# Reordering the stages of an eight-image wavelet, attention and convolution kernel

### What does this kernel compute?

```python
n = _gn(x)
ll, lh, hl, hh = _dwt_haar(n)
filt = relu(_conv(concat([lh, hl], 1), w_high1, groups=2, pad=1))
filt = relu(_conv(filt, w_high2))
qkv = _conv(_conv(ll, w_qkv), w_dwconv, groups=3 * C, pad=1)
v = qkv[:, 2 * C:] * filt + qkv[:, 2 * C:]
# 8x8 windows: queries from ll rolled by 4, values from v not rolled; 4 heads of 8 channels
qn = q / maximum(norm(q, axis=-2), 1e-12)
attn = softmax((einsum('bhdn,bhdm->bhnm', qn, qn) + bias) * temperature)
out = einsum('bhdm,bhnm->bhdn', vv, attn)
out = _conv(roll(window_reverse(out), (SHIFT, SHIFT), (2, 3)), w_proj)
yh = relu(_conv(concat([lh, hl, hh], 1), w_highout, groups=3, pad=1))
y = x + _idwt_haar(out, *split(yh, 3))
```

### What was edited?

The order of TensorE's tiles changes: the lh and hl convolutions come after the second h1 pair, and filt_1 stands before the last pair; the mean tile of the next image runs in the middle of the first h1 pair. Four of the six high-band evictions go from ScalarE to VectorE (take_high), and the copy of vt_1 goes from VectorE to ScalarE, after the second exponential. ScalarE's four small activations of log and exponential are grouped, so that one pair of table loads serves an image. The sums buffer has four chunks and is transformed in place, and the normalisation of chunks 2 and 3 is spread among the exponentials. Five of the twenty fills are issued by GpSimd. x is loaded two images ahead, behind the stores and before the fills in SyncE's order. In the set-up, image 0 is loaded in eight chunks of columns, each with its semaphore, its statistics come first on VectorE, and the scaling and splitting of the weights moves from ScalarE and GpSimd to VectorE among the chunks of the Haar transform. Left out below are semaphore declarations, views, step counts, and the removed lines of the functions that are printed above. The helper fill issues the five DMAs of one quarter of the fills (part 0 for high parts, 1 for low parts) on the engine that it is given, bands_of names the bands within one chunk of sums, and placing gives the two views of one copy into values.

```diff
-BANK_OF = {"ss_0": 0, "ss_1": 1, "v_0": 2, "hh_0": 3, "proj_0": 6, "proj_1": 7, "h1_0": 4, "h1_1": 5, "mean": 6,
-           "v_1": 0, "hh_1": 1, "var": 7, "lh_0": 2, "hl_0": 3, "filt_0": 6, "h1_2": 4, "h1_3": 5, "lh_1": 0, "hl_1": 1,
-           "filt_1": 7, "vt_0": 6, "vt_1": 7}
+BANK_OF = {"ss_0": 0, "ss_1": 1, "v_0": 2, "hh_0": 3, "proj_0": 6, "proj_1": 7, "mean": 6, "h1_0": 4, "h1_1": 5,
+           "var": 7, "v_1": 0, "hh_1": 1, "filt_0": 6, "h1_2": 4, "h1_3": 5, "lh_0": 2, "hl_0": 3, "filt_1": 7, "lh_1": 0,
+           "hl_1": 1, "vt_0": 6, "vt_1": 7}
...
-        sums = sb("sums", [P, 2, 2, 2 * CR, HW])
-        lows = sb("lows", [P, 2, 2, CR, HW])
+        sums = sb("sums", [P, CH, 2, 2 * CR, HW])
...
-        squares = sb("squares", [P, QPIX])
...
+        squares = h1[:, :, :].rearrange("p a b -> p (a b)")
...
-        FILL_DMAS = 4 * len(PIECES)
+        FILL_DMAS = 3 * len(PIECES)
+        FILL_LOW_DMAS = len(PIECES)
...
+            def fill_low(img, prev):
+                if prev is not None:
+                    wait_tile(pool, prev, "hl_1")
+                pool.wait_ge(lowed, CH * (img.i + 1))
+                need(pool, idle_step, img.i)
+                pool.tensor_tensor(idle[:, 1:2], eps[:, :], eps[:, :], ALU.add).then_inc(idle_step, 1)
+                fill(pool, 1, 0, filled_low)
...
-            low_parts(FIRST)
             then(pool.memset(values[:, :, :, :, :], 0.0))
             assert step[0] == POOL_STEPS, step[0]
+            low_parts(FIRST)
+            pool.wait_ge(dve_cleared, 3)
+            fill_low(FIRST, None)
...
+                    fill_low(nxt, img)
...
-            for q in range(NQ):
-                load(FIRST, q)
+            for c in range(XQ // RUN):
+                load_first(c)
...
             sp.wait_ge(normed, CH)
+            for half in range(2):
+                fill(sp, 0, half, filled)
             sp.wait_ge(lowed, CH)
-            for part in range(2):
-                for half in range(2):
-                    fill(part, half)
+            fill(sp, 1, 1, filled)
             sp.wait_ge(w_turned, 1)
...
-                    if during is not None:
-                        wait_tile(sp, during, ("hh_1", "hl_0", "h1_3", "hl_1")[q])
+                    if during is not None and q > 0:
+                        wait_tile(sp, during, ("h1_3", "hl_0", "filt_1")[q - 1])
                     store(img, q)
-            def fills(img, prev):
+            def next_fills(img, prev):
                 wait_tile(sp, prev, "hl_1")
                 sp.wait_ge(normed, CH * (img.i + 1))
                 for half in range(2):
-                    fill(0, half)
+                    fill(sp, 0, half, filled)
                 sp.wait_ge(lowed, CH * (img.i + 1))
-                for half in range(2):
-                    fill(1, half)
+                fill(sp, 1, 1, filled)
             def step_image(img, nxt, prev):
                 if prev is not None:
-                    fills(img, prev)
-                if nxt is not None:
-                    need(sp, stored[nxt.place], 16 * X_DMAS * nxt.trip)
+                    store_spread(prev, img)
+                after = IMAGES[img.i + 2] if img.i + 2 < B else None
+                if after is not None:
+                    need(sp, stored[after.place], 16 * X_DMAS * after.trip)
                     for q in range(NQ):
-                        if prev is not None:
-                            sp.wait_ge(scored, UNITS * prev.i + 2 * q + 2)
-                        load(nxt, q)
-                if prev is None:
-                    sp.wait_ge(bias_ready, 1)
-                    sp.dma_start(bias_parts[N:P, :], bias_low[:, :]).then_inc(bias_low_loaded, 16)
-                else:
-                    store_spread(prev, img)
+                        if q > 0:
+                            sp.wait_ge(scored, UNITS * img.i + (0, 1, 2, 4)[q])
+                        load(after, q)
+                if nxt is not None:
+                    next_fills(nxt, img)
+            for q in range(NQ):
+                load(IMAGES[1], q)
+            sp.wait_ge(bias_ready, 1)
+            sp.dma_start(bias_parts[N:P, :], bias_low[:, :]).then_inc(bias_low_loaded, 16)
             over_images(step_image)
...
+            def norm_low_low(img, c):
+                act.wait_ge(split, CH * img.i + (c + 1))
+                rows = slice(CR * c, CR * c + CR)
+                low_low_raw, _, _ = bands_of(c)
+                nc.scalar.activation(low_low_rows[:, rows, :], low_low_raw, ACT.Identity,
+                                     scale=scale[:, :], bias=shift[:, :])
+                nc.scalar.activation(staged_rows[:, 0, BAND_LL, rows, 2:PITCH], low_low_raw, ACT.Identity,
+                                     scale=scale[:, :], bias=shift[:, :])
+            def norm_bands(img, c):
+                rows = slice(CR * c, CR * c + CR)
+                _, low_high, pair = bands_of(c)
+                high = staged_rows[:, 0, :, rows, 2:PITCH]
+                nc.scalar.activation(high[:, BAND_LH], low_high, ACT.Copy, scale=scale[:, :])
+                nc.scalar.activation(high[:, BAND_HL:BAND_HH + 1], pair, ACT.Copy, scale=scale[:, :]).then_inc(normed, 1)
+            def scale_bands(img, c):
+                act.wait_ge(normed, CH * img.i + (c + 1))
+                nc.scalar.activation(sums[:, c, 1], sums[:, c, 1], ACT.Copy, scale=scale[:, :])
+                _, _, pair = bands_of(c)
+                nc.scalar.activation(pair[:, 0], pair[:, 0], ACT.Copy, scale=scale[:, :]).then_inc(scaled, 1)
...
+                norm_low_low(img, c)
+                norm_bands(img, c)
+                scale_bands(img, c)
...
+            act.wait_ge(set_up, W_STEPS + 2)
             for g in range(2):
-                nc.scalar.activation(w_part[:, 0, :, g, 1, :], w_high[:, g], ACT.Copy)
-            act.wait_ge(w_lowed, 1)
-            for g in range(2):
-                last = nc.scalar.activation(w_part[:, 1, :, g, 1, :], w_part[:, 1, :, g, 0, :], ACT.Copy)
+                for d in range(2):
+                    last = nc.scalar.activation(w_part[:, 0, :, g, d, :], w_high[:, g], ACT.Copy)
             last.then_inc(w_parted, 1)
...
                 log_norms(img)
-                invert_norms(img)
-                need(act, gated, 2 * img.i)
-                value(0)
-                need(act, merge_step, 4 * img.i)
-                high(2, 0)
                 if prev is not None:
                     need(act, merged, img.i - 1)
                     project(img, 0)
                     project(img, 1)
+                need(act, gated, 2 * img.i)
+                value(0)
                 hidden(0)
                 hidden(1)
-                mask_queries(img)
-                value(1)
-                high(2, 1)
                 if nxt is not None:
                     log_variance(nxt, img)
                     invert_deviation(nxt)
+                invert_norms(img)
+                value(1)
                 filt(0)
                 if nxt is not None:
                     norm_ready(nxt)
                     norm_chunk(nxt, 0)
+                hidden(2)
+                hidden(3)
+                if nxt is not None:
+                    norm_chunk(nxt, 1)
+                filt(1)
+                need(act, merge_step, 4 * img.i)
                 high(0, 0)
                 high(1, 0)
-                hidden(2)
-                hidden(3)
-                if nxt is not None:
-                    norm_chunk(nxt, 1)
-                filt(1)
-                high(0, 1)
-                high(1, 1)
-                if nxt is not None:
-                    norm_chunk(nxt, 2)
-                    norm_chunk(nxt, 3)
-                for u in range(UNITS):
+                mask_queries(img)
+                if nxt is not None:
+                    norm_low_low(nxt, 2)
+                exp_unit(img, 0)
+                if nxt is not None:
+                    norm_bands(nxt, 2)
+                    scale_bands(nxt, 2)
+                exp_unit(img, 1)
+                place_values(img, 1)
+                exp_unit(img, 2)
+                if nxt is not None:
+                    norm_low_low(nxt, 3)
+                exp_unit(img, 3)
+                if nxt is not None:
+                    norm_bands(nxt, 3)
+                exp_unit(img, 4)
+                if nxt is not None:
+                    scale_bands(nxt, 3)
+                for u in range(5, UNITS):
...
-                dve.wait_ge(x_loaded[img.place], 16 * X_DMAS * (img.trip + 1))
+                if img is not FIRST:
+                    dve.wait_ge(x_loaded[img.place], 16 * X_DMAS * (img.trip + (img.place > 0)))
                 for j in range(XQ // 512):
+                    if img is FIRST and j * 512 % RUN == 0:
+                        dve.wait_ge(x_first[j * 512 // RUN], 16 * NQ)
...
+            def take_high(img, j, half):
+                name = f"{('lh', 'hl', 'hh')[j]}_{half}"
+                b = BANK_OF[name]
```

(108 more changed lines are left out.)

80 lines of the change are left out of this document (19 added, 61 removed).

### What did one profiled run look like?

How to read it: one execution, slowest core, us unless ns; L and a number is a source line. 1 busy time by engine, 2 the same in 40 slices (tenths; PEclk the granted TensorE clock), 3 DMA queues, 4 the chain that set the end, 5 groups by cost and what they waited for, 6 DMA issues and landing times.

```text
span 591.9 us, 26207 instructions
## 1 busy us (share of the span) xinstructions
PE 466.7 (79%) x12018; PEld 259.1 (44%) x12018; DVE 407.3 (69%) x558; ACT 351.0 (59%) x518; POOL 118.8 (20%) x168
## 2 busy tenths in 40 slices
PE   0132868699959997899869996999799968998960
PEld 0131345355625454455535552546354534564520
DVE  4855183598685985699569966896868956932762
ACT  1681448446973598439944796469745884383420
POOL 2564003500160005300350016001500063000000
PEclk9999979699987998799969997999799997999985
DMA  7004700371426514570637254634366145114006
GB/s 158 5 1 110 183 3 3 83 182 31 107 59 157 119 39 109 121 174 5 146 83 172 42 110 96 166 71 95 70 141 137 40 108 130 23 39 110 3 1 142
DMA packets 27196, 52.88 MB, mean 89 GB/s; under 512 B 8432, under 2 KB 12752, under 8 KB 27088
## 3 DMA queue, kind: packets, MB, share of 16 engines
q1 hardware_dynamic: 26752, 51.03, 38.0%
q10 hardware_dynamic: 336, 0.19, 0.2%
HBM read 17.08 MB, written 16.78 MB: 57 GB/s over the span
## 4 chain that ended last, share of the span: by engine, by line
PE 42%; DVE 19%; SPq 11%; ACT 11%; issue 5%; POOL 5%; DMA 3%; ACTq 0%; DVEq 0%; POOLq 0%
PE scores L1003 12%; PE scores L1031 8%; SPq L428 7%; PE bank L1003 5%; PE scores L1023 4%; SPq L415 4%; PE group L1046 4%; POOL staged L348 4%; PE group L1052 3%; DVE values L897 3%; DVE x_all L874 3%; DVE bn L693 2%; PE group L1064 2%; DVE lows L733 2%; DMA x_all<-in_x 2%
## 5 line engine op out<-in xcount | busy, mean ns | idle before, releaser
L1003 PE MATMUL scores<-stack,w_conv 64*32 64x512 f16 x4608 | 134.8, 384 | 1.4 <-DMA stack<-staged 1.4
L599 ACT ACTIVATE probs<-scores,t_unit 128x1024 f32<-128x1024 f32 x64 | 71.2, 1113 | 105.5 <-PE scores L1031 105.5
L1003 PEld LDWEIGHTS scores<-stack,w_conv 64*32 64x32 f16 x4608 | 64.7, 93 | 75.5 <-issue 20.0
L348 POOL TENSOR_TENSOR staged<-low_low,staged 128x256 f16<-128x256 f32 x32 | 24.7, 771 | 356.1 <-ACT staged L516 356.0
L908 DVE RECIPROCAL inv_sum<-group 128x256 f32<-128x256 f32 x32 | 56.1, 1754 | 41.3 <-PE group L1052 41.3
L1031 PE MATMUL scores<-quer,q_unit 32*64 32x256 f32 x1024 | 81.5, 439 | 0.0
L1003 PE MATMUL bank<-stack,w_conv 64*32 64x512 f16 (+1 forms) x2736 | 71.0, 352 | 1.3 <-issue 1.2
L1023 PE MATMUL scores<-bias_parts,flip_h 128*128 128x512 f16 x128 | 45.4, 442 | 31.3 <-DVE values L897 31.3
L1003 PEld LDWEIGHTS bank<-stack,w_conv 64*32 64x32 f16 x2736 | 59.7, 93 | 11.0 <-issue 3.9
L1031 PEld LDWEIGHTS scores<-quer,q_unit 32*64 32x64 f32 x1024 | 36.7, 149 | 45.4 <-issue 39.1
L728 DVE TENSOR_TENSOR sums<-x_all 128x512 f32<-128x512 f32 x32 | 22.8, 711 | 47.4 <-POOL staged L348 47.4
(11 more groups left out here) (127 smaller groups left out, 620.6 us busy)
## 6 DMA issues: line engine op xcount, KB each, us to landing
x_all<-in_x SPq DMA_DIRECT2D x128, 128.0 KB, 3.5
out<-x_all SPq DMA_DIRECT2D x128, 128.0 KB, 2.5
stack<-staged SPq DMA_DIRECT2D x96, 132.0 KB
stack<-staged SPq DMA_DIRECT2D x32, 99.0 KB
stack<-staged SPq DMA_DIRECT2D x32, 33.0 KB
highs<-in_L_conv_rel_bias_table SPq DMA_DIRECT2D x8, 8.0 KB
probs<-in_L_conv_w_highout ACTq DMA_DIRECT2D x3, 36.0 KB, 4.2
probs<-in_L_conv_w_high ACTq DMA_DIRECT2D x2, 36.0 KB, 3.2
```

What stands on the lines that cost most here:

```text
L348: last = pool.tensor_tensor(low[:, band], whole, high[:, band], ALU.subtract)
L599: nc.scalar.activation(probs[:, u % 2], scores[u % 2][:, :, :, :], ACT.Exp, scale=t_unit[:, :]).then_inc(exped, 1)
L1003: last = nc.tensor.matmul(bank[BANK_OF[name]][C * t:C * t + C, at:at + HW * rows], w_conv[2 * C * half:2 * C * half + 2 * C, split, pair, ...
```

### How fast was the old version?

| | before |
|---|---|
| time, median of 3 runs | 597.07 us (591.81 to 600.68) |
| time of the profiled execution | 593.92 us, its span 591.9 us |
| PE busy | 466.7 us (79%), granted clock 0.916 on the mean |
| DVE busy | 407.3 us (69%) |
| ACT busy | 351.0 us (59%) |
| POOL busy | 118.8 us (20%) |

### What was predicted before the run?

The prediction took TensorE to set the period, busy 55.8 us of one image's 62.0 us. Its terms, 35 + 28 + 8 - 16 = 55 us, taken from 597 us gave 542 us, range 522 to 573.

### Did it help?

Change in run time: -6.8%.

| | before | after |
|---|---|---|
| time, median | 594.44 us of 4 runs (590.74 to 600.68) | 552.18 us of 4 runs (550.96 to 555.09) |
| ratio after / before | | 0.9316, 95% interval 0.9235 to 0.9396 |
| span of the profiled execution | 591.9 us | 549.2 us |
| PE busy, granted clock | 466.7 us, 0.916 | 451.2 us, 0.957 |
| DVE busy | 407.3 us (69%) | 435.3 us (79%) |

What follows compares the result with a forecast made beforehand.

Steps and rivals of the forecast that it cites:

- TensorE sets the period: Whole image: TensorE, busy 55.8 of 62.0 us, bounds the kernel; its 5.6 us of waits before attention can be recovered.
- Both waits vanish, 35 us in all: Before attention: waits for values copies and gated values nearly vanish, 5.6 less 1.2 us for masked queries, 4.4 an image.
- The clock, 28 us: Attention matmuls: if idle time let the clock fall, an estimated 3.5 us an image comes back, 28 us in all.
- The set-up, 8 us: Ahead of the first convolution: 30.5 us shrink by some 8, a third of the fills leaving the path or overlapping.
- Late fills and a loaded VectorE, 16 us off: Each image: VectorE gains four evictions, loses one copy, holds TensorE at times; fills due later; 2 us an image lost.
- The slower outcome named in the prediction: After attention: last fills land late, TensorE idles some 6 us, its clock falls; 605 us, chance of slower 0.05.

### Why the prediction came true, and where its steps were off

The forecast was 542 us with a range of 522 to 573; measured were 552.18 us, a gain of 42 us where 55 had been summed up. The direction and the range held, two mechanisms were right, and one step was missing.

**The main cause.** The kernel before was held by two loops of nearly the same length, and the change opens both. One is TensorE's: convolutions, a wait of 31.3 us in the run for the copies into values and 13.6 us for the gated values, and score matmuls at the lower clock behind it. The other runs through SyncE's queue: statistics, Haar transform, normalisation, fills, then the loads of x behind the fills, and only then the next statistics. In the kernel before, the chain of work that ended last goes through the fills and loads in two images and through attention in five. With TensorE's wait filled by matmuls it goes through the fills and loads in all six images that have loads behind their fills, and the time stays; with the loads alone put ahead of the fills it goes through attention in all seven.

The times say the same. Each part added to the kernel before brings next to nothing: splitting the copies changed nothing (ratio 0.9988), loading ahead gave 0.9872, keeping the clock up with filler matmuls gave 0.9976, and the last two together 0.9712. Each part taken back from the kernel after destroys most of the gain: putting the fills ahead of the loads again gave 597.4 us, all of the gain; putting the second copy back on VectorE, with TensorE waiting for both, gave 586.65 us; normalising ahead of the exponentials gave 578.7 us. The losses of the three parts taken back, 45.2 + 34.5 + 26.5 us, add up to far more than the 42 us gained, which is possible only where the parts depend on one another. The first of them is so large also because the ring had grown: from statistics to fills it took 41.1 us in that run against 34.1 us in the kernel before, with the normalisation now among the exponentials.

**"TensorE sets the period."** This was half of the truth, and it is the step that failed. The prediction counted 5.6 us of waiting an image as free to take. A run with filler matmuls in that wait shows it was not: with the clock raised from 0.916 to 0.962 the time stayed at 594.48 us, and 13.7 us of new waiting for the statistics appeared. The loads two images ahead, which the prediction did not price at all, are what let the rest through. That the sum came out near was luck in this respect: the change happened to contain them. A sign was in the trace: in one image VectorE's statistics waited 1.08 us for x, in the next 0.83 us, and in two others 2.14 and 2.70 us, each time at the end of loads that stood behind the fills. TensorE lost less than 1 us to them in all. Such short waits mark a loop that is about to become the longer one.

**Both waits vanish, 35 us in all.** Right in kind, and more than was said: 44.9 us went, 1.8 us came for the masked queries, where 9.6 us had been allowed for. The prediction gave the credit to the reordered convolutions and the copies. They were not alone: with the copies split in the kernel before, the wait moved to ScalarE's first exponential, 25.2 us of it, and with the normalisation put back ahead of the exponentials in the kernel after a wait of 33.5 us for them appeared. Only with the normalisation spread among the exponentials does attention start early.

**The clock, 28 us.** The attention matmuls gave back 25.9 us: 81.5 to 69.9 us for the queries, 45.4 to 38.6 us for the bias, 45.7 to 41.9 and 43.8 to 40.1 us for the weighting; the other convolutions, 71.0 to 68.8 us, gave 2.2 us. That is the 28 us taken. But 12.4 us of it were lost again in the convolutions into scores. In six images the first pair's 144 matmuls stand behind the wait for the fills and take 5.81 us where they took 4.16 us before, 9.9 us in all; most of the rest is in image 0. The net of all matmuls was 15.5 us. That idle time brings the clock down, which the prediction made a condition, was borne out by the filler matmuls in TensorE's wait: the granted clock rose to 0.962 with the same attention behind it. The Trainium skill, in "TensorE: Matmul & The Clock Gate", section "HAM oscillation — how this bites in real kernels", describes a like pattern, a matmul loop that meets a DMA wait in every turn and starts each turn slowly again; the trace agrees in six images, one of them with a wait of 2.27 us for the fills and a granted clock of 0.95 in the convolutions' stretch behind it. It does not in the seventh, where the 144 matmuls behind a wait of 1.85 us took 4.54 us in two pieces.

**The set-up, 8 us.** Mis-sized. The first convolution began at 59.87 us instead of 62.59 us, 2.7 us earlier. (The 30.5 us counted as lying ahead of it reached 1.9 us into it.) The fills started at 46.95 us instead of 48.29 us, because VectorE now does the weights' scaling between its chunks, and its last chunk ended at 44.7 us. Not a third of the fills left SyncE's queue but a quarter, five of twenty, and the wait for the fills grew from 1.4 to 3.0 us.

**Late fills and a loaded VectorE, 16 us off.** Right in kind, too small. The wait for the fills grew by 18.7 us, 17.1 us of them in the images after the first, and the slower convolutions behind it cost 9.9 us: 27 us together. It comes from ScalarE: the last high part is normalised after the fourth exponential, at 343.57 us in one image, and the fills start at 343.64 us; with the normalisation put back ahead of the exponentials the wait was 3.0 us, all of it in image 0. It does not come from the loads, since with the loads behind the fills the wait was 23.4 us. VectorE, busy 79% of the span, held TensorE nowhere in the steady images. Giving five fills to GpSimd did not clear it either. The Trainium skill says in "DMA: Bandwidth & Descriptors", section "Issuing engines are not separate DMA queues", that transfers issued by different engines share the same DMA engines, and that only issue time is saved. The trace agrees as far as it goes: fifteen issues took 12.39 us on SyncE in one image where twenty had taken 14.34 us, and the DMA share in attention's stretch was 0.78. No run took the split back, so its worth stays open.

**The slower outcome named in the prediction**, that waits only move to the fills, did happen in part: the wait for the fills grew by 18.7 us while 44.9 us of waiting went.

Besides the split of the fills, three things stay open. One is the worth of the convolution order by itself. With the order undone in the kernel after the time was 621.33 us, but 4.25 us of query masking then stood between the gate convolution and its eviction, so the figure prices the order and the place of the masking together. The second is the sums buffer with four chunks instead of two: VectorE's waits for GpSimd ahead of the Haar transform, 47.4 us in all before and a link of the ring's chain in the run with the wait filled, are gone from the list after, and no run put the smaller buffer back. The third is the last step down to 552.18 us: the best kernel built up from the one before, with the loads ahead and the wait filled, took 576.98 us.

### What carries over to other kernels?

Look for loops through the in-order queues, not only for the waits of the busiest engine: follow one image's data from load to load over every engine, and see through which loop the chain that ended last goes in each image. Adding up the time from one statistics to the next tells nothing, as it gives the period of any kernel. When two loops are nearly equally long, an experiment that shortens one of them shows little, and neither of its parts may be called worthless until the other loop is open. Before a wait is counted as gain, list every engine that ends at nearly the same moment, and ask which wait the earlier start will bring forward.

### What did the runs show of the hardware?

A wait of 2.03 to 3.27 us for the fills was followed by slower convolutions in six images of the kernel after: 144 matmuls took 5.81 us instead of 4.16 us. The length of the wait does not decide it alone. With the second copy back on VectorE the same 144 matmuls took 4.16 and 4.17 us behind waits of 3.13 and 3.14 us, and with the fills ahead of the loads 4.17 us behind one of 2.38 us. What else decides it, these runs do not show. The 112 matmuls on constant data, whose results nobody read, raised the mean granted clock of the span from 0.916 to 0.962.
